# An eviction moved ahead of a reduction on ScalarE, and two weight copies moved later on VectorE

**Profile.** One profiled execution on the slowest core, in us unless ns is written; L12 is line 12 of the kernel. 1 busy time (PEld: TensorE's weight loads), 2 busy tenths in 40 slices (PEclk: granted clock), 3 DMA queues, 4 the chain that ended last, 5 costly groups with the idle time before them and its releaser, 6 DMA issues. The chain is left out here.

```text
span 1211.8 us, 18042 instructions
## 1 busy us (share of the span) xinstructions
PE 1057.5 (87%) x5547; PEld 493.1 (41%) x5565; DVE 740.9 (61%) x1426; ACT 604.0 (50%) x902; POOL 441.5 (36%) x483
## 2 busy tenths in 40 slices
PE   0475889899679999999999995999997999989995
PEld 0243444454323323433432222445543555555542
DVE  6979977776668667557556725674543443534347
ACT  6897988888315666456556672554210111111110
POOL 1100443432210124122332432000275888889064
PEclk9987999999869999999999997998998999999998
DMA  8223900000110211201101101320397789895587
GB/s 326 90 103 122 353 22 1 1 1 1 52 31 24 73 28 42 73 24 35 42 23 32 33 20 54 99 66 8 114 383 166 190 200 205 199 196 138 155 282 262
DMA packets 140399, 129.32 MB, mean 107 GB/s; under 512 B 89860, under 2 KB 105604, under 8 KB 139816
## 3 DMA queue, kind: packets, MB, share of 16 engines
q1 hardware_dynamic: 131368, 98.48, 28.3%
q0 software_dynamic: 8672, 29.76, 7.9%
q10 hardware_dynamic: 288, 0.20, 0.1%
HBM read 63.85 MB, written 38.65 MB: 85 GB/s over the span
## 5 line engine op out<-in xcount | busy, mean ns | idle before, releaser
L1256 ACT ACTIVATE prob<-p_col,mask_col,any_key 128x512 f32<-128x512 f32 x256 | 185.7, 779 | 109.4 <-PE p_col L1388 108.0
L1460 DVE CUSTOM_DVE_ANT_0 ajunk<-p_row,mask_row 128x512 bf16<-128x512 f32 x256 | 166.8, 685 | 68.2 <-PE p_row L1339 67.6
L1352 PE MATMUL p_out<-prob,v 128*64 128x512 f32 x512 | 138.1, 618 | 0.1
L1339 PE MATMUL p_row<-ks,early_place 99*128 99x512 f16 x256 | 102.4, 404 | 14.2 <-DVE top L1460 11.4
L1171 POOL TENSOR_TENSOR o<-sum_a,rec 32x512 f32<-32x512 f32 x30 | 37.9, 1264 | 192.3 <-DMA rec<-inv_d 190.1
L1388 PE MATMUL p_col<-early_place,ks 101*128 101x512 f16 x256 | 95.3, 385 | 0.7 <-ACT prob L1256 0.3
L2329 PE MATMUL s_gate<-mw,sxT 128*128 x468 | 78.9, 320 | 12.0 <-DMA sxT<-x_slots 8.8
L2410 DVE SCALAR_TENSOR_TENSOR shid<-s_up,ssilu 128x352 f32<-128x352 f32 x39 | 20.4, 524 | 103.7 <-PE s_up L2329 103.7
L2287 ACT ACTIVATE ssilu<-s_gate 128x352 f32<-128x352 f32 x39 | 18.1, 463 | 128.7 <-PE s_gate L2329 128.7
L2342 PE MATMUL s_down<-mw,shT 128*128 (+1 forms) x351 | 82.0, 379 | 0.0
L2329 PE MATMUL s_up<-mw,sxT 128*128 x468 | 76.8, 314 | 0.0
(11 more groups left out here) (328 smaller groups left out, 2079.9 us busy)
## 6 DMA issues: line engine op xcount, KB each, us to landing
x_slots<-nought SPq DMA_DIRECT2D x3, 3328.0 KB, 18.6
y_slots<-y SPq DMA_DIRECT2D x39, 256.0 KB, 2.3
early_place<-in_ctx SPq DMA_DIRECT2D x8, 1024.0 KB, 5.5
mstg<-in_L_ffn_gate_w POOLq DMA_DIRECT2D x6, 704.0 KB, 6.6
mstg<-in_L_ffn_up_w POOLq DMA_DIRECT2D x6, 704.0 KB, 6.0
x<-in_x SPq DMA_DIRECT2D x4, 1024.0 KB, 7.2
w<-in_L_ffn_w SPq DMA_DIRECT2D x1, 4096.0 KB, 18.1
w<-in_L_ffn_w SPq DMA_DIRECT2D x4, 1024.0 KB, 4.9
```

Of the source, the lines that this page charges most:

```text
L1256: nc.scalar.activation(prob[s % 4][:, c, :], p_col[c][:], ACT.Exp, bias=mask_col[:, b, k:k + 1], scale=any_key[:, b:b + 1]).then_inc(t_exp, 1)
L1339: nc.tensor.matmul(p_row[g % 2][:], qs[0:ROWS_R, j, g, t * P:(t + 1) * P], ks[b % 2][0:ROWS_R, g, :], start=True, stop=True).then_inc(t_ro ...
L1352: mm = nc.tensor.matmul(p_out[pr][c * 2 * DH:(c + 1) * 2 * DH, :], v1[b % 2][:, k, g, :], prob[n % 4][:, c, :], start=(k == 0), stop=(k == ...
L1460: nc.vector.tensor_tensor_reduce(junk[:, g % 2, :], p_row[g % 2][:], mask_row[:, blk // HPG, :], 1.0, -3e38, ALU.add, ALU.max, top[blk % 2 ...
```

**Old kernel.**

| | before |
|---|---|
| median of 3 runs | 1213.47 us (1212.68 to 1213.49) |
| the profiled execution's own time | 1213.49 us |
| its span in the trace | 1211.8 us |
| TensorE (PE) busy | 1057.5 us, 87% |
| VectorE (DVE) busy | 740.9 us, 61% |
| ScalarE (ACT) busy | 604.0 us, 50% |
| GpSimd (POOL) busy | 441.5 us, 36% |

**Computes.**

```python
# first layer, attention part: both sides rounded to e4m3 in blocks of 128, then a product
xq = quant_dequant_act_1x128(layernorm(x));  wq = quant_dequant_weight_128x128(ctx)
x = x + tanh(g_xattn[0]) * einsum('emk,enk->emn', xq, wq)
# first layer, feed-forward part
def bitlinear158(x, w):
    xn = simple_rms_norm(x)                       # x / |x| * sqrt(d)
    xq = round(xn * 127 / max|xn|) / scale        # per token
    wq = clip(round(w / mean|w|), -1, 1) * mean|w|
    return einsum('bsi,oi->bso', xq, wq)
h = gelu(gelu(bitlinear158(layernorm(x), w1)))    # 2048 hidden columns
x = x + tanh(g_ffn[0]) * bitlinear158(h, w2)
```

**Modification.** On ScalarE, `columns_hidden(t - 1)` (the eviction of the first transposed half of the tile before, to bf16) is issued before the Square of tile t instead of after it. On VectorE, the copies of weight pair 4 are issued after `statistics(1)` instead of before the second half of `quantise_x(3)`, and those of pair 5 after `largest(1)` instead of before `normalise(1)`. All the instructions, their operands and the semaphore values they wait for stay as they are.

```diff
                 nc.scalar.activation(h[u][:], h[u][:], ACT.Gelu).then_inc(b_gelu2, 1)
+                if t >= 1:
+                    columns_hidden(t - 1)
                 act.wait_ge(b_gelu2, t + 1)
                 nc.scalar.activation(h_junk[:], h[u][:], ACT.Square, accum_out=hsq[:, t:t + 1]).then_inc(b_hsq, 1)
-                if t >= 1:
-                    columns_hidden(t - 1)
             columns_hidden(NT - 1)
...
             largest(0)
             residual(2, 2, 3)
-            columns_w(4)
             quantise_x(3, (1,))
             quantise(0)
             residual(2, 3, 4)
             statistics(1)
-            columns_w(5)
+            columns_w(4)
             normalise(1)
             largest(1)
+            columns_w(5)
             residual(3, 0, 1)
             columns_w(6)
```

**Forecast.** The prediction took no engine as full in the GELU loop and a one-tile chain of 8.3 us against 8.02 as the bound. Loop 4, end 4 and copies 2 made 10 us more: 1223.5 us, range 1218 to 1229.

**After the run.** New time over old: 1.0057, so slower.

| | before | after |
|---|---|---|
| median | 1213.01 us (20 runs) | 1220.12 us (20 runs) |
| lowest to highest | 1208.79 to 1222.04 | 1214.59 to 1230.79 |
| span in the trace | 1211.8 us | 1218.6 us |

The ratio is 1.0057, with a 95% interval of 1.0039 to 1.0076: the change makes the kernel slower by 6.9 us in the ratio's terms (0.0057 x 1213) and by 6.8 us between the two traces. The ratio leaves out slow runs, those over 1.5% above the fastest of the same kernel, which the table's span from lowest to highest includes.

The account below looks back on a forecast made before the run.

Parts of the forecast that it names:

- The core of the mechanism: ScalarE's GELU loop: tile t-1's eviction stands before tile t's Square, so its wait falls on the Square too; no work removed.
- the ring: GELU loop: Square, GpSimd scale, VectorE quantising, transposes, eviction; 7.30 us plus about 1.0, so 8.3 against 8.02 a tile.
- One premise: Per-tile GELU loop: no engine is full; TensorE, ScalarE, GpSimd and VectorE pass a tile round in 8.02 us.
- The term for the loop: GELU loop: 0.3 us a tile, 4 us over sixteen tiles, counting some more where group statistics occupy GpSimd.
- The term for the end: End of the GELU loop: the last Square must wait for tile 14's eviction, about 4 us later; 4 us more.
- The term for the weight copies: First stage: pair 4's copies about 7 us later, behind the statistics; after TensorE's slack, 2 us left at the loop's start.
- The strongest case for the other side: Whole kernel: earlier quantising and statistics, and later idle times, swallow all three delays; 1212 us; chance of within 0.2% 0.07.

**Why the prediction was right in direction and range, and 3 us too high.**

The change made the kernel 0.57% slower (interval 0.39 to 0.76%), from a median of 1213.0 us to 1220.1. The forecast was 1223.5 us with a range of 1218 to 1229: a cost of 10 us, of which 6.9 came.

**The main cause is the eviction ahead of the Square.** Put in alone it gave 1218.8 us and a ratio of 1.0034 (1.0000 to 1.0068), and it lengthened the stretch from TensorE's transposes of weight pair 4 (at some 135 us) to the eviction of the last tile (at some 306 us) from 170.4 to 175.1 us. The later weight copies alone gave 1211.8 us and a ratio of 0.9983 (0.9951 to 1.0016), and that stretch took 171.3 us, against 170.4 and 171.8 in two traces with the copies in their old place.

**The core of the mechanism was read rightly: a wait moved in front of work that others need.** ScalarE used to do the Square of a tile and then wait for TensorE's transposes of the tile before; now it waits first, and the Square, and the scale that GpSimd makes from it, come later by the wait and the eviction's 1.0 us. This made the tiles one ring: Square, GpSimd, quantising on VectorE, transposes, eviction, next Square. The last lap of it in the changed kernel, by the timeline of all engines:

```profile
304.34 1.90 ACT L486 ACTIVATE magic<-w 128x2048 bf16<-128x2048 f32 x1
...
306.49 0.23 POOL L327 TENSOR_SCALAR b_hms<-b_hsq 128x1 f32<-128x1 f32 x1 [5.03 <-ACT magic L486]
306.87 0.56 POOL L328 TENSOR_TENSOR b_r<-b_hms,neg_half 128x1 f32<-128x1 f32 x1
307.66 0.31 POOL L330 TENSOR_SCALAR b_clip<-b_hmax,b_r 128x1 f32<-128x1 f32 x1 [0.23 <-POOL b_r L328]
308.12 0.56 POOL L331 TENSOR_TENSOR b_inv<-b_clip,neg_ones 128x1 f32<-128x1 f32 x1
308.87 0.27 POOL L332 TENSOR_SCALAR b_k<-b_inv,b_r 128x1 f32<-128x1 f32 x1 [0.18 <-POOL b_inv L331]
...
309.17 1.29 DVE L783 TENSOR_SCALAR w<-w,b_k 128x2048 f32<-128x2048 f32 x1 [3.16 <-POOL b_k L332]
...
310.51 0.62 PE L564 MATMUL po<-identq,w 128*128 128x128 f16 x8 [2.31 <-DVE w L783]
...
311.23 1.11 ACT L463 ACTIVATE ctxT<-po,b_lift 128x1024 bf16<-128x1024 f16 x1 [4.89 <-PE po L564]
```

Each engine is released by the one above it, and five GpSimd instructions on a single column take 2.7 us (306.49 to 309.17 at VectorE). With those 2.7 us taken out of the ring (the scale made from the sum of the tile before, which gives wrong values) the time from the eviction of tile 2 to that of tile 15 was 108.7 us, against 112.7 with the eviction ahead and the ring whole and 107.8 before the change. So the ring through GpSimd carries 4.0 of the 4.9 us that the eviction cost there. In the waits of the loop's stretch, GpSimd's for the Square and VectorE's for GpSimd's scale have about doubled. The kernel before, then the changed one (waiter, awaited, us in total, times, longest):

```profile
POOL b_hms L327 <- ACT magic L484: 28.0, 8, 5.4
DVE w L783 <- POOL b_k L332: 24.1, 11, 4.0
```

```profile
POOL b_hms L327 <- ACT magic L486: 57.3, 11, 5.6
DVE w L783 <- POOL b_k L332: 44.3, 16, 4.0
```

**One premise was wrong: that no engine is full in the loop.** In an even tile of the kernel before (window, its length, then the busy us of PE, PEld, DVE, ACT and POOL) TensorE was busy 7.97 of 8.02 us, and its timeline shows no idle time there:

```profile
269.37:277.39 8.02, 7.97 (x53) 4.25 (x53) 4.83 (x5) 7.50 (x7) 2.16 (x6) 1.00 0.00 0
```

So 8.02 us is, by these records, TensorE's own work for a tile, and a ring through the other engines costs only what it takes beyond that.

**The term for the loop, 4 us, was too large; it was 2.6 (tile 1 to 13), and the even tiles were bound by something else.** The forecast took the ring as 7.30 us plus the eviction, 8.3 us against 8.02 a tile. But 7.30 us, read in the old last tile, held 0.4 us of other waits: 0.25 for the row maximum (GpSimd stood idle 0.48 us ahead of L330 there, and 0.23 in the changed kernel) and 0.16 for a product that TensorE was still doing. In the changed kernel the same chain took 6.89 us (304.34 to 311.23). So the ring is 7.9 us, as the last two tiles show, which came 7.89 and 7.90 us apart, and by itself it is below 8.02. The even tiles took 8.09 us, and stayed there with GpSimd out of the ring. By the timeline, what bound them is that the wait and the eviction also delay ScalarE's next GELU and `q1T`, which TensorE's product needs ahead of the transposes. Before the change `q1T` was ready 1.9 us before that product started, after it 0.06 us (first the kernel before, then the changed one):

```profile
280.40 0.69 ACT L457 ACTIVATE q1T<-pst,b_lift 128x512 bf16<-128x512 f16 x1
...
282.98 1.89 PE L555 MATMUL pair<-w1T,q1T 128*128 128x512 bf16 x8
```

```profile
284.06 0.69 ACT L457 ACTIVATE q1T<-pst,b_lift 128x512 bf16<-128x512 f16 x1
...
284.81 1.90 PE L555 MATMUL pair<-w1T,q1T 128*128 128x512 bf16 x8
```

That is 0.07 us a tile, not 0.3. The tiles beside group work paid more, 11.28 instead of 10.79 us for tile 5 to 6. There GpSimd and VectorE are busy with statistics, and the quantising that used to run ahead no longer could: with GpSimd out of the ring the same tile took 10.78 us. Tile 1 to 2 took 11.77 instead of 10.59 us; the paragraph on the clock below comes back to it.

**The term for the end, 4 us, was nearly right: 3.4.** The last two intervals took 15.79 us instead of 12.40. The last Square started at 304.34 instead of 298.54, of which 2.0 us is what the tiles up to 13 had already lost; the 3.8 us that are left became 3.4, because the chain behind the Square took 6.89 instead of 7.30 us.

**The term for the weight copies, 2 us, was right at the loop's start and wrong in the sum.** TensorE waited 7.1 us for the copies, and the first w1 product started 2.0 us later against the mark (the transposes of pair 4). But the trace shows what the forecast left out: the granted clock. In the old order TensorE, after its idle times of 3.1 us (ahead of the first w1 product) and 2.0 us (ahead of tile 0's transposes), ran some of its work at 1.2 GHz, in one trace at tile 1 (an interval of 9.69 us instead of 8.03), in another in the first w1 product (6.55 us instead of 3.62). With the late copies the granted clock was 1.00 from 152 to 184 us in all three traces; with the copies in their old place it was so in none of five. Why is not settled: these idle times had shrunk to 0.93 and 1.6 us, and the clock had been low just before, at 142 to 152 us (0.66), but a low clock there (0.83) had not kept the later one away in the kernel before. The Trainium skill, "TensorE: Matmul & The Clock Gate", section "What's actually happening", says that the array runs at 1.2 GHz after idleness and that the number of slow matmuls varies from run to run of one kernel. The traces agree with the first: behind the idle time of 7.1 us eight transposes took 1.01 us instead of 0.61. What varies here is more than a number: between two traces of the old order the slow matmuls lie 20 us apart.

The clock gave back 1.7 us between the evictions of tiles 0 and 1, but not in the sum, and this is why the two parts of the change do not add up: alone they lengthened the stretch by 4.7 and 0.8 us, together by 6.5. From tile 0 to 2 the kernel took 20.3 us with a slow clock at tile 1, with the Square first as with the eviction first (one trace each); without it, it took 18.7 us with the Square first (two traces) and 19.8 with the eviction first (three traces). So the eviction's order costs 1.1 us there only where the slow clock does not hide it, and of the 1.7 us only 0.5 are left at tile 2 (20.28 against 19.80 us).

**The sum.** 2.2 us up to the first eviction (2.02 and 0.22), less 1.7 from the clock, 2.6 for the tiles to 13, 3.4 at the end: 6.5 us. The whole of it goes through to the attention stage, whose first product starts 5.4 us later in the span (the transposes of pair 4 themselves lie 1.2 us earlier in the second trace). The strongest case for the other side, that later idle times swallow all three delays, didn't come about: nothing after the loop took up the loss.

**What to carry to other kernels.**

On an engine with a fixed order, an instruction that waits belongs behind the work that others are waiting for, not in front of it: ask of each moved instruction whether its operand is there when the engine reaches it (the bracket with the idle time says so) and which engine uses the result of what now stands behind it. Measure a chain's length without the waits inside it that won't be there in the new order, then look for a second ring through the same instruction, and for the engine that is full in the old order: the longest of the three sets the period. A delay that changes where TensorE is idle can return part of its price through the clock, and a slow clock can hide the price of another part, so a part of a change should be priced to the end of the stage, and against more than one trace.

**What the runs showed of the hardware.**

Two traces of the same order of work had the drop of TensorE's clock in different places: 178 to 182 us in one (where the first w1 product of sixteen matmuls ran at full speed), 158 to 165 us in the other (6.55 us). An idle time of 7.1 us had half the clock behind it (eight transposes in 1.01 us instead of 0.61). In all five traces with the weight copies in their old place TensorE stood idle 2.85 to 3.07 us ahead of the first w1 product and 1.98 to 2.01 us ahead of tile 0's transposes, and the clock fell behind one of the two, in one trace behind both. In the three traces with late copies these idle times were 0.93 and 1.58 to 1.61 us, and the clock fell behind neither. The runs show no more than that the two go together: no run changed the idle times alone, and what decides between the places stays open.
